# Second attention of a two-block transformer kernel: squares summed by two rounded products, projections further ahead

## The chip, the cores and the metric

The kernel runs on one core of one Trainium2 chip. A core has TensorE (PE), VectorE (DVE), ScalarE (ACT), GpSimd (POOL) and SyncE (SP). The metric is the device time of one execution in microseconds, the median of several runs.

## The reference

The input x has 16 batches of 256 rows of 128. The kernel computes two residual blocks. The second one is attention with l2-normed q and k, followed by a mixture of experts:

```python
x = x + _layernorm(_L0_attn_ref(_layernorm(x), w_qkv, w_out))
x = x + _layernorm(_L0_ffn_ref(_layernorm(x), ...))
# inside _L0_ffn_ref, H = 16 heads of DH = 64, S = 256:
h = layernorm(x, ln_g, ln_b)
q = l2norm((h @ Wq)) * q_scale          # per head
k = l2norm((h @ Wk)) * k_scale
logits = einsum('bhid,bhjd->bhij', q, k) * 10.0, causal mask
out = softmax(logits) @ v ; out = out @ Wo
h = layernorm(out); gate = softmax(h @ gate_w + gate_b)
moe = sum over 8 experts of gate * (gelu(h @ w1 + b1) @ w2 + b2)
return layernorm(moe)
```

`l2norm` divides each row of a head by the root of the sum of its squares plus 1e-12.

## The kernel before

Three stages follow one another: the first attention (up to about 298 us), the second attention (to about 982 us), and the experts. Each engine has its own program, written out by hand in the order in which it runs; an engine waits only on semaphores (names such as `b_k`, counted up by the instruction that produces).

The change is in the second attention. It goes through 16 batches, of which 14 are turns of a hardware loop, and in each batch through NP = 8 pairs of heads; one **step** p below is the work of one turn of `for p in range(NP)` on each engine. A pair's 128 columns are two heads of 64. The pieces, with the engine that does them:

- `b_project_qk` (PE, L728 to L730): q and k of a pair, each as three products of a rounded input and a rounded remainder. `b_project_v` (PE, L742 to L744): v for one token tile.
- `b_squares` (ACT, L1056): the squares of q and k. `b_norms` on PE (L752): their sums over each head, one float32 product 128x512 with a block matrix of ones. `b_norms` on ACT (L1066, L1068): the logarithm and the exponential that make the inverse root `rr`.
- `b_normalize_qk` (DVE, L1355, L1357): q and k times `rr`. `b_scores` (PE, L761, L763).
- `b_maxes` (DVE, L1364, L1367): mask and maximum for one head; `b_exp_head` (ACT, L1074, L1076): its exponentials and sums; `b_sums` (DVE): reciprocals; `b_normalize` (POOL, L407): scaling; `b_turn_probs` (PE, L772), `b_turned` (DVE, L1379), `b_values` (PE, L782), `b_out` (ACT, L1052).

Beside the steps, each batch has **late pieces**: the batch before gets its output projection (PE, L795, 32 products), its statistics, the inverse root of its variance (ACT, L927, L929), its norm, the gate's logits (PE, L806) and the gate itself (DVE, ACT); the batch after gets its input's two layer norms (`b_norm_x`, DVE, steps 0 to 3), its transposition (PE) and two copies (`b_turned_x`, ACT, L1043, L1045). POOL also rounds the experts' weights (L395, L398).

An instruction behind a waiting one on the same engine waits with it; that order is the program's order, in the functions `b_batch`.

## Time and profile before

| | |
|---|---|
| three runs, us | 1382.24, 1387.43, 1378.13 (median 1382.24) |
| profiled execution, us | 1379.58, span 1377.8 |
| mean granted TensorE clock | 0.986 |
| busy over the span | PE 95%, ACT 79%, DVE 75%, POOL 34% |
| second attention, one loop batch | 41.85 us |

The span is from the first to the last instruction of the profiled execution. A busy share is an average over the three stages; ends of matmuls are modelled, so that a PE row can be longer than the time to the start of the next one, which is what counts below. An arrow `<-` in brackets names what ended an engine's idle time.

### The profile page before, as it was taken

Reading aid. Unit: us, or ns where it says so; the run is one execution under the profiler, and the core shown is the slowest. Engines: PE = TensorE matmul, PEld = TensorE weight load, DVE = VectorE, ACT = ScalarE, POOL = GpSimd, SP = SyncE. Lnnn points to the kernel's source line nnn. Section 1 sums busy time; section 2 is a strip of 40 time slices with the busy share of each in tenths; the row PEclk is TensorE's granted clock in tenths of the full one; section 3 lists DMA queues with packets and bytes.
Section 4 is the critical chain, followed back from the end, with each engine's and each line's share of the span. In section 5 each row is a group of like instructions: output and inputs, shape, how many; then the busy total and the mean of one; then the engine's idle time right before and its main releaser. Section 6 shows DMA issues by size and latency. Waiting matters only on the chain.

```text
span 1377.8 us, 28928 instructions
## 1 busy us (share of the span) xinstructions
PE 1305.8 (95%) x9158; PEld 925.3 (67%) x9158; DVE 1035.6 (75%) x3966; ACT 1088.2 (79%) x2709; POOL 462.6 (34%) x571
## 2 busy tenths in 40 slices
PE   5999999979999999999999999999799999999994
PEld 3566666546676766767667676676587877787783
DVE  5688888837777777777877777776367888878886
ACT  2788888869888898888988888987587777777772
POOL 1122332124333444333443333444123233323332
PEclk9999999989999999999999999999899999999997
DMA  2000010000000000000000000000131111111100
GB/s 70 4 4 4 4 65 4 4 17 9 9 4 4 8 8 8 8 0 8 8 8 8 8 0 8 8 0 1 39 80 46 54 54 39 54 54 50 50 23 16
DMA packets 26643, 29.21 MB, mean 21 GB/s; under 512 B 2060, under 2 KB 16966, under 8 KB 26566
## 3 DMA queue, kind: packets, MB, share of 16 engines
q1 hardware_dynamic: 26566, 28.22, 7.2%
q8 instruction: 43, 0.70, 0.2%
q14 instruction: 34, 0.28, 0.1%
HBM read 25.46 MB, written 2.23 MB: 20 GB/s over the span
## 4 chain that ended last, share of the span: by engine, by line
PE 83%; ACT 7%; DVE 6%; issue 3%; POOL 1%; DMA 0%; POOLq 0%; ACTq 0%; SPq 0%; DVEq 0%
PE twin L878 11%; PE twin L889 10%; PE bank L752 9%; PE bank L782 6%; PE twin L772 6%; PE bank L633 5%; PE twin L795 4%; PE twin L564 4%; PE twin L763 3%; PE twin L761 3%; PE twin L558 3%; PE bank L742 3%; PE twin L728 2%; PE twin L729 2%; PE twin L730 2%
## 5 line engine op out<-in xcount | busy, mean ns | idle before, releaser
L407 POOL TENSOR_TENSOR shared<-shared,rblk 128x384 f32<-128x384 f32 x256 | 211.9, 828 | 402.1 <-DVE rblk L1374 402.1
L1141 ACT ACTIVATE twin<-twin,vcols 128x512 f32<-128x512 f32 x256 | 171.5, 670 | 83.3 <-PE twin L878 81.5
L1463 DVE TENSOR_TENSOR hid_lo<-twin,hid_hi 128x512 fp32r<-128x512 f32 x256 | 166.3, 686 | 64.3 <-ACT hid_hi L1148 59.3
L1218 DVE TENSOR_REDUCE nm<-twin 128x4 f32<-128x1024 f32 x128 | 156.7, 1224 | 49.2 <-PE twin L558 42.6
L433 POOL TENSOR_TENSOR khat<-khat,rr 128x512 f32<-128x512 f32 x56 | 72.7, 1299 | 263.1 <-DVE rr L1480 263.1
L1379 DVE COPY shared<-twin 128x384 f32<-128x384 f32 x256 | 142.1, 555 | 12.6 <-PE twin L772 3.2
L1148 ACT CAST hid_hi<-twin 128x512 fp32r<-128x512 f32 x256 | 147.6, 614 | 0.0
L980 ACT ACTIVATE hTres<-twin 128x1024 f32<-128x1024 f32 x128 | 131.6, 1030 | 16.7 <-PE twin L564 16.4
L752 PE MATMUL bank<-sq,blockones 128*128 128x512 f32 x256 | 137.0, 617 | 4.6 <-ACT sq L1056 2.2
L772 PE MATMUL twin<-ident,shared 128*128 128x128 f32 x768 | 132.8, 281 | 3.4 <-POOL shared L407 1.8
L1364 DVE CUSTOM_DVE_ANT_0 shared<-twin,causal 128x128 f32<-128x128 f32 x256 | 73.3, 286 | 77.3 <-issue 76.2
L1076 ACT ACTIVATE shared<-shared,nmax 128x256 f32<-128x256 f32 x256 | 127.5, 498 | 0.0
L1066 ACT ACTIVATE rr<-bank,eps 128x512 f32<-128x512 f32 x128 | 87.9, 687 | 35.6 <-PE bank L752 31.5
L878 PE MATMUL twin<-hc_hi,w_hi 128*128 128x512 f32 x256 | 103.0, 402 | 11.1 <-DVE hid_lo L1463 10.4
L782 PE MATMUL bank<-shared,work 128*64 128x256 f32 (+1 forms) x1024 | 112.2, 340 | 0.7 <-DVE shared L1379 0.7
L1367 DVE CUSTOM_DVE_ANT_0 shared<-twin,causal 128x256 f32<-128x256 f32 x256 | 107.5, 420 | 0.0
L1074 ACT ACTIVATE shared<-shared,nmax 128x128 f32<-128x128 f32 x256 | 102.6, 401 | 1.8 <-DVE nmax L1367 1.8
L761 PEld LDWEIGHTS twin<-khat,qTs 64*128 64x128 f32 x512 | 38.5, 184 | 96.9 <-issue 94.8
L889 PE MATMUL twin<-hid_hi,w_hi 128*128 128x512 f32 x256 | 101.3, 396 | 1.6 <-DVE hid_lo L1463 1.6
L772 PEld LDWEIGHTS twin<-ident,shared 128*128 128x128 f32 x768 | 84.5, 140 | 26.4 <-issue 23.3
L878 PE MATMUL twin<-hc_lo,w_hi 128*128 128x512 f32 x256 | 101.3, 396 | 0.0
L889 PE MATMUL twin<-hid_lo,w_hi 128*128 128x512 f32 x256 | 101.3, 396 | 0.0
(176 smaller groups left out, 3293.4 us busy)
## 6 DMA issues: line engine op xcount, KB each, us to landing
work<-gates_t SPq DMA_DIRECT2D x64, 256.0 KB, 3.2
fin<-in_L_ffn_w SPq DMA_DIRECT2D x16, 256.0 KB, 2.8
out<-fin SPq DMA_DIRECT2D x8, 256.0 KB, 2.4
xres<-in_L_attn_x SPq DMA_DIRECT2D x3, 512.0 KB, 7.0
stk<-nmT SPq DMA_DIRECT2D x64, 8.0 KB
wqkvo<-in_L_ffn_Wq SPq DMA_DIRECT2D x1, 512.0 KB, 3.8
wqkvo<-in_L_ffn_Wk SPq DMA_DIRECT2D x1, 512.0 KB, 4.6
wqkvo<-in_L_ffn_Wv SPq DMA_DIRECT2D x1, 512.0 KB, 5.3
```

Source lines behind the costliest of these rows:

```text
L407: nc.gpsimd.tensor_tensor(pr, pr, rblk[:, p % 2, t, :].unsqueeze(2).broadcast_to([P, 3, P]), ALU.mult).then_inc(b_pn, 1)
L752: nc.tensor.matmul(N2[:, :], blockones[:, :], sq[:, :, :].rearrange("p a s -> p (a s)"), start=True, stop=True).then_inc(b_n_ps, 1)
L772: last = nc.tensor.transpose(T2[:, n * P:(n + 1) * P], prob2[:, h % 4, n * P:(n + 1) * P], ident[:, :])
L782: last = nc.tensor.matmul(OV2[t * D2:(t + 1) * D2, j * P:S], vpair[:, p % 8, j, t * D2:(t + 1) * D2], prob2T[:, p % 2, t, 2 * j * P:(2 + j ...
L878: last = nc.tensor.matmul(HB[c][:, :], w[:, e, c * P:(c + 1) * P], h[:, ch % 2, :], start=(i == 0), stop=(i == 2))
L889: last = nc.tensor.matmul(EB[s % 2][:, :], w[:, e * FC + c, :], h[:, s % 2, c, :], start=(c == 0 and i == 0), stop=(c == FC - 1 and i == 2))
L980: nc.scalar.activation(probT[:, slot:slot + 2, :, :].rearrange("p h j s -> p (h j s)"), ST2[u % 2][:, :], ACT.Exp).then_inc(a_exp, 1)
L1141: nc.scalar.activation(HB[c][:, :], HB[c][:, :], ACT.Gelu_apprx_tanh, bias=vcols[:, b1_at:b1_at + 1], scale=1.0).then_inc(c_gelu, 1)
L1148: nc.scalar.copy(hid_hi[:, s % 2, c, :], HB[c][:, :]).then_inc(c_hi, 1)
L1218: nc.vector.tensor_reduce(dst, src[:, :].rearrange("p (t i s) -> p t i s", t=2, i=ST), X_AXIS, ALU.max, negate=True).then_inc(a_max, 1)
L1379: nc.vector.tensor_copy(prob2T[:, p % 2, t, :], T2[:, 0:3 * P]).then_inc(b_pT, 1)
L1463: nc.vector.tensor_tensor(hid_lo[:, s % 2, c, :], HB[c][:, :], hid_hi[:, s % 2, c, :].bitcast(F32), ALU.subtract).then_inc(c_lo, 1)
```

## The change

The sums of squares are made by two products of rounded operands instead of one float32 product: DVE rounds the squares (`b_high_squares`), POOL makes the remainder (`b_low_squares`), and PE multiplies both by a rounded matrix of ones. q and k are projected three pairs ahead (two before), and the sums are made two pairs ahead (one before). The rounded input of a batch has two buffers, so a loop turn holds two batches. The reciprocals of a head are one instruction instead of two, and POOL scales a head in two instructions instead of one. Orders change on PE, ACT and DVE.

```diff
+        blocks = sb("blocks", [P, P], F32R)
...
+        xT_at = (nc.sbuf_base + 31) // 32 * 32
         xT = sb("xT", [P, 2, S])
+        sq_lo = over("sq_lo", xT_at, [P, 2 * S], F32R)
...
-        hT_hi, hT_lo = (over(f"hT_{n}", work_at + (3 * H2 * D2 + i * S) * 4, [P, S], F32R) for i, n in enumerate(("hi", "lo")))
+        hT_hi, hT_lo = ([over(f"hT_{n}0", work_at + (3 * H2 * D2 + i * S) * 4, [P, S], F32R)] for i, n in enumerate(("hi", "lo")))
+        sq_hi = over("sq_hi", work_at + (3 * H2 * D2 + 2 * S) * 4, [P, 2 * S], F32R)
...
+        onat_at = (nc.sbuf_base + 31) // 32 * 32
         onat = sb("onat", [P, ST, P])
+        hT_hi.append(over("hT_hi1", onat_at, [P, S], F32R))
+        oT_at = (nc.sbuf_base + 31) // 32 * 32
         oT = sb("oT", [P, S])
+        hT_lo.append(over("hT_lo1", oT_at, [P, S], F32R))
...
-        rblk = sb("rblk", [P, 2, 2, 3])
+        rblk = sb("rblk", [P, 2, 2, ST])
...
                 for t in range(2):
-                    if more and p == NP - 3 and t == 1:
+                    if more and p == 4 and t == 0:
                         b_low_hT(b + 1)
                     h = 2 * p + t
                     pool.wait_ge(b_rec, b * H2 + (h + 1))
-                    pr = prob2[:, h % 4, :].rearrange("q (n s) -> q n s", n=3)
-                    nc.gpsimd.tensor_tensor(pr, pr, rblk[:, p % 2, t, :].unsqueeze(2).broadcast_to([P, 3, P]),
-                                            ALU.mult).then_inc(b_pn, 1)
+                    for i, cols in enumerate((slice(0, P), slice(P, 3 * P))):
+                        pr = prob2[:, h % 4, cols]
+                        last = nc.gpsimd.tensor_tensor(pr, pr, rblk[:, p % 2, t, i:i + 1].broadcast_to([P, (i + 1) * P]), ALU.mult)
+                    last.then_inc(b_pn, 1)
                     if keep and p == 6 and t == 0:
                         b_keep_input(b - 1)
...
-                nc.gpsimd.tensor_tensor(hT_lo[:, :], hT[:, :], hT_hi[:, :].bitcast(F32), ALU.subtract).then_inc(b_hT_lo, 1)
+                nc.gpsimd.tensor_tensor(hT_lo[b % 2][:, :], hT[:, :], hT_hi[b % 2][:, :].bitcast(F32), ALU.subtract).then_inc(b_hT_lo, 1)
+
+            def b_low_squares(n):
+                pool.wait_ge(b_sq_hi, n + 1)
+                if n >= 1:
+                    pool.wait_ge(b_n_ps, n)
+                nc.gpsimd.tensor_tensor(sq_lo[:, :], sq[:, :, :].rearrange("p a s -> p (a s)"), sq_hi[:, :].bitcast(F32),
+                                        ALU.subtract).then_inc(b_sq_lo, 1)
...
+            for n in range(3):
+                b_low_squares(n)
             for b in range(NB):
                 for p in range(NP):
+                    if b * NP + p + 3 < NB * NP:
+                        b_low_squares(b * NP + p + 3)
...
-                    pe.wait_ge(b_ln, b * NP - 1)
+                    pe.wait_ge(b_ln, b * NP - 2)
...
             def b_norms(b, p, start, after_x):
                 if after_x:
                     pe.wait_ge(b_hT_hi, b + 2)
-                pe.wait_ge(b_sq, b * NP + (p + 1))
+                pe.wait_ge(b_sq_lo, b * NP + (p + 1))
+                if start:
+                    pe.wait_ge(s_blocks, 1)
                 if not start:
                     pe.wait_ge(b_ln, b * NP + p)
-                nc.tensor.matmul(N2[:, :], blockones[:, :], sq[:, :, :].rearrange("p a s -> p (a s)"),
-                                 start=True, stop=True).then_inc(b_n_ps, 1)
+                nc.tensor.matmul(N2[:, :], blocks[:, :], sq_hi[:, :], start=True, stop=False)
+                nc.tensor.matmul(N2[:, :], blocks[:, :], sq_lo[:, :], start=False, stop=True).then_inc(b_n_ps, 1)
...
-            def b_batch(b, first, last_batch):
+            def b_batch(b, half, first, last_batch):
...
-                    if more:
-                        b_norms(nb, np_, False, p == NP - 2 and not last_batch)
                     b_scores(b, p, first)
                     if ahead:
-                        b_project_v(ab, ap, first and p < 3)
+                        b_project_v(ab, ap, (half + p // (NP - 2)) % 2, first and p < 3)
+                    if not first or p >= 2:
+                        b_turn_probs(*back(b, p, 2), 1, False)
+                    if p < NP - 3 or not last_batch:
+                        b_project_qk(*ahead_of(b, p, 3), (half + p // (NP - 3)) % 2)
+                    if ahead:
+                        b_norms(ab, ap, False, p == NP - 4 and not last_batch)
                     if turn:
                         b_turn_probs(*back(b, p, 1), 0, first and p == 1)
-                    if ahead:
-                        b_project_qk(ab, ap)
-                    if p == NP - 3 and not last_batch:
-                        b_turn_x(b + 1, False)
+                    if not first and p == 2:
+                        b_epilogue(b - 1, p)
                     if not first or p >= 2:
                         if ahead:
                             pe.wait_ge(b_v, ab * NP + (ap + 1))
                         b_values(*back(b, p, 2), first and p == 2)
-                    if turn:
-                        b_turn_probs(*back(b, p, 1), 1, False)
-                    if not first:
+                    if p == 3 and not last_batch:
+                        b_turn_x(b + 1, False)
+                    if not first and p != 2:
...
+            b_norms(0, 1, False, False)
+            b_project_qk(0, 2, 0)
+            b_batch(0, 0, True, False)
+            with pe.Fori(0, NB // 2 - 1) as two:
+                b_batch(two * 2 + 1, 1, False, False)
+                b_batch(two * 2 + 2, 0, False, False)
+            b_batch(NB - 1, 1, False, True)
...
                                      scale=vcols[:, R_G:R_G + 1])
-                nc.scalar.activation(hT_hi[:, :], N2[:, 0:S], ACT.Identity, bias=vcols[:, R_B:R_B + 1],
+                nc.scalar.activation(hT_hi[half][:, :], N2[:, 0:S], ACT.Identity, bias=vcols[:, R_B:R_B + 1],
...
             def b_squares(b, p):
                 act.wait_ge(b_qk_ps, b * NP + (p + 1))
+                if not isinstance(b, int) or b * NP + p >= 1:
+                    act.wait_ge(b_sq_lo, b * NP + p)
                 nc.scalar.activation(sq[:, :, :], QK2[p % 2][:, :].rearrange("p (a s) -> p a s", a=2), ACT.Square).then_inc(b_sq, 1)
...
+                if t == 1 and (not first or p >= 2):
+                    act.wait_ge(b_t, b * H2 + (h - 3))
...
-            def b_batch(b, first, last_batch):
+            def b_batch(b, half, first, last_batch):
...
                     ahead = p < NP - 2 or not last_batch
                     ab, ap = (b, p + 2) if p < NP - 2 else (b + 1, p + 2 - NP)
-                    if not first or p >= 3:
-                        b_out(*((b, p - 3) if p >= 3 else (b - 1, p - 3 + NP)), first)
-                    if more:
-                        b_norms(nb, np_)
+                    if ahead:
+                        b_load_v(ab, ap)
+                    b_exp_head(b, p, 0, first)
+                    if p < NP - 3 or not last_batch:
+                        b_squares(*((b, p + 3) if p < NP - 3 else (b + 1, p + 3 - NP)))
+                    if ahead:
+                        b_norms(ab, ap)
                     if not first:
                         b_epilogue_early(b - 1, p)
-                    if ahead:
-                        b_load_v(ab, ap)
-                    b_exp_head(b, p, 0)
-                    if not first:
                         b_epilogue_mid(b - 1, p)
                     if p in (0, 2) and not last_batch:
                         b_rsqrt(p // 2, b + 2)
-                    if ahead:
-                        b_squares(ab, ap)
-                    if p == NP - 3 and not last_batch:
-                        b_turned_x(b + 1)
-                    b_exp_head(b, p, 1)
+                    if not first or p >= 2:
+                        b_out(*((b, p - 2) if p >= 2 else (b - 1, p - 2 + NP)), first)
+                    if p == 3 and not last_batch:
+                        b_turned_x(b + 1, 1 - half)
+                    b_exp_head(b, p, 1, first)
...
+
+            dve.wait_ge(s_const, 6)
+            nc.vector.tensor_copy(blocks[:, :], blockones[:, :]).then_inc(s_blocks, 1)
...
+            def b_high_squares(b, p):
+                dve.wait_ge(b_sq, b * NP + (p + 1))
+                if not isinstance(b, int) or b * NP + p >= 1:
+                    dve.wait_ge(b_n_ps, b * NP + p)
+                nc.vector.tensor_copy(sq_hi[:, :], sq[:, :, :].rearrange("p a s -> p (a s)")).then_inc(b_sq_hi, 1)
...
-                nc.vector.reciprocal(rblk[:, p % 2, t, 0:2], sums[:, p % 2, t, :])
-                nc.vector.reciprocal(rblk[:, p % 2, t, 2:3], sums[:, p % 2, t, 1:2]).then_inc(b_rec, 1)
+                nc.vector.reciprocal(rblk[:, p % 2, t, :], sums[:, p % 2, t, :]).then_inc(b_rec, 1)
...
+                    if more:
+                        b_normalize_qk(nb, np_)
+                    b_maxes(b, p, 0)
+                    if not first or p >= 2:
+                        b_turned(*((b, p - 2) if p >= 2 else (b - 1, p - 2 + NP)), 1)
+                    if not first or p >= 1:
+                        b_sums(pb, pp, 1)
+                    b_maxes(b, p, 1)
+                    if p < NP - 3 or not last_batch:
+                        b_high_squares(*((b, p + 3) if p < NP - 3 else (b + 1, p + 3 - NP)))
+                    b_sums(b, p, 0)
+                    if not first or p >= 1:
+                        b_turned(pb, pp, 0)
                     if not first:
                         b_epilogue_early(b - 1, p, link)
-                    if p in (0, 2) and not last_batch:
+                    if p == 0 and not last_batch:
                         b_norm_x(b + 1, p, link)
-                    if not first or p >= 1:
-                        b_sums(pb, pp, 1)
-                    b_maxes(b, p, 0)
-                    b_maxes(b, p, 1)
-                    if not first or p >= 1:
-                        b_turned(pb, pp, 0)
-                    b_sums(b, p, 0)
-                    if more:
-                        b_normalize_qk(nb, np_)
-                    if not first or p >= 1:
-                        b_turned(pb, pp, 1)
                     if not first:
                         b_epilogue_late(b - 1, p, link)
-                    if p in (1, 3) and not last_batch:
-                        b_norm_x(b + 1, 1 if p == 1 else 3, link)
-
+                    if p == 1 and not last_batch:
+                        b_norm_x(b + 1, 1, link)
+                        b_norm_x(b + 1, 2, link)
+                    if p == 2 and not last_batch:
+                        b_norm_x(b + 1, 3, link)
+
...
+            with dve.Fori(0, NB // 2 - 1) as two:
+                for half in range(2):
+                    link = Link(dve, b_link, two * (2 * B_LINKS) + (half * B_LINKS + n_first))
+                    b_batch(two * 2 + (1 + half), link, False, False)
+                    assert link.n == B_LINKS, (link.n, B_LINKS)
```

Two places show how the order moves. In DVE's program of a loop batch, step 1, where the next batch's input is normed (`tmp<-xres`) and its statistics are taken (`BN_STATS`, `BN_AGGR`). Before, from the scaling of q and k of the next pair:

```order
L1355 SCALAR_TENSOR_TENSOR qTs<-twin,qks,rr 128x256
L1357 TENSOR_TENSOR khat<-twin,rr 128x256
L1379 COPY shared<-twin 128x384
L1182 REGISTER_ALU
L1184 TENSOR_SCALAR tmp<-xres,mv,rstd 128x128 x2
L39 REGISTER_ALU
L1174 BN_STATS bst<-tmp 128x6 x2
L39 REGISTER_ALU
L478 MEMSET pad 128x1
L1178 BN_AGGR mv<-bst 128x2 x2
L1373 RECIPROCAL rblk<-sums 128x2
L1374 RECIPROCAL rblk<-sums 128x1
```

After the change, from the new cast of the squares to the scaling of q and k:

```order
L1399 CAST sq_hi<-sq 128x512
L1415 RECIPROCAL rblk<-sums 128x2
L1420 COPY shared<-twin 128x384
L1218 REGISTER_ALU
L1220 TENSOR_SCALAR tmp<-xres,mv,rstd 128x128 x2
L39 REGISTER_ALU
L1210 BN_STATS bst<-tmp 128x6 x2
L39 REGISTER_ALU
L499 MEMSET pad 128x1
L1214 BN_AGGR mv<-bst 128x2 x2
L1391 SCALAR_TENSOR_TENSOR qTs<-twin,qks,rr 128x256
L1393 TENSOR_TENSOR khat<-twin,rr 128x256
```

The scaling of q and k (`qTs`, `khat`) stood before the norm and the statistics; now it stands behind them, as the first piece of the next step.

In ACT's program of a loop batch, step 3, around the inverse root of the variance of the batch before (`rstd`, waiting on `b_mv2`). Before, it stood between the two heads' exponentials, and the copies of the turned input stood two steps later:

```order
L1061 COPY work<-bank 128x2x128 [waits b_v_ps]
L1072 REGISTER_ALU
L1074 ACTIVATE shared,sums<-shared,nmax 128x128 [waits b_m]
L1076 ACTIVATE shared,sums<-shared,nmax 128x256
L927 ACTIVATE rstd<-mv,epsln 128x2 [waits b_mv2]
L929 ACTIVATE rstd<-rstd 128x2 [waits b_lnv2]
L1056 ACTIVATE sq<-twin 128x512 [waits b_qk_ps]
L1072 REGISTER_ALU
L1074 ACTIVATE shared,sums<-shared,nmax 128x128 [waits b_m]
L1076 ACTIVATE shared,sums<-shared,nmax 128x256
```

After the change:

```order
L1087 ACTIVATE sq<-twin 128x512 [waits b_sq_lo,b_qk_ps]
L1097 ACTIVATE rr<-bank,eps 128x512 [waits b_n_ps]
L1099 ACTIVATE rr<-rr 128x512 [waits b_ln]
L956 ACTIVATE rstd<-mv,epsln 128x2 [waits b_mv2]
L958 ACTIVATE rstd<-rstd 128x2 [waits b_lnv2]
L1080 REGISTER_ALU
L1081 COPY work<-bank 128x256 [waits b_pv]
L1072 ACTIVATE hT<-bank,vcols 128x256 [waits b_hT_ps]
L1074 ACTIVATE hT_hi_53<-bank,vcols 128x256
L1103 REGISTER_ALU
L1107 ACTIVATE shared,sums<-shared,nmax 128x128 [waits b_t,b_m]
L1109 ACTIVATE shared,sums<-shared,nmax 128x256
```

The inverse root now stands behind the logarithm and the exponential of the sums, ahead of the copy of the output; the two copies of the turned input follow, and the second head's exponentials come last.

## Rows read from the trace of the kernel before

**Rows 1.** Windows, one loop batch: length, then busy PE, PEld, DVE, ACT, POOL; PE clock.

```profile
646.99:688.84 41.85, 41.70 (x306) 28.89 (x306) 31.51 (x172) 36.16 (x115) 16.54 (x21) 1.00 0.02 6
```

**Rows 2.** Chain that ended last: start us, us, what; output projection, then one expert product.

```profile
646.99 3.57 PE twin L795 x32
...
991.73 2.80 PE twin L889 x12
```

**Rows 3.** Timeline of PE, one pair step: start us, us, engine, line, operation.

```profile
842.19 1.02 PE L752 MATMUL bank<-sq,blockones 128*128 128x512 f32 x2
843.14 0.49 PE L761 MATMUL twin<-khat,qTs 64*128 64x128 f32 x4
...
844.00 0.39 PE L742 MATMUL bank<-wqkv_hi,hT_hi 128*128 128x256 f32 x1
...
844.46 0.49 PE L772 MATMUL twin<-ident,shared 128*128 128x128 f32 x3
844.70 0.36 PE L728 MATMUL twin<-hT_hi,wqkv_hi 128*128 128x256 f32 x1
...
845.59 0.87 PE L782 MATMUL bank<-shared,work 128*64 128x256 f32 x8
...
846.87 1.13 PE L752 MATMUL bank<-sq,blockones 128*128 128x512 f32 x2
```

**Rows 4.** Timeline of ACT, one pair step with two extra pieces.

```profile
661.05 0.69 ACT L1066 ACTIVATE rr<-bank,eps 128x512 f32<-128x512 f32 x1 [0.53 <-PE bank L752]
661.77 0.64 ACT L1068 ACTIVATE rr<-rr 128x512 f32<-128x512 f32 x1
662.31 0.55 ACT L1084 ACTIVATE h2T<-twin,vcols 128x256 f32<-128x256 f32 x1
662.76 0.36 ACT L1061 COPY work<-bank 128x256 f32<-128x256 f32 x1
663.01 0.41 ACT L1074 ACTIVATE shared<-shared,nmax 128x128 f32<-128x128 f32 x1
...
663.90 0.59 ACT L1056 ACTIVATE sq<-twin 128x512 f32<-128x512 f32 x1
664.37 0.57 ACT L1043 ACTIVATE hT<-bank,vcols 128x256 f32<-128x256 f32 x1
...
665.27 0.41 ACT L1074 ACTIVATE shared<-shared,nmax 128x128 f32<-128x128 f32 x1
```

**Rows 5.** Windows of ACT: the two instructions of one inverse root.

```profile
678.35:678.77 0.42, 0.39 (x4) 1.00 0.00 0
```

**Rows 6.** Windows of DVE: input's norm, statistics, logits, gates, q/k scaling, one head's maxima.

```profile
684.77:685.40 0.63, 0.59 (x4) 1.00 0.00 0
685.40:686.09 0.69, 0.65 (x6) 1.00 0.00 0
665.47:666.29 0.82, 0.70 (x4) 1.00 0.00 0
670.81:671.59 0.78, 0.58 (x5) 1.00 0.00 0
688.04:688.88 0.84, 0.80 (x4) 1.00 0.00 0
686.77:687.33 0.56, 0.56 (x8) 1.00 0.00 0
```

**Rows 7.** Groups by line: busy us, mean ns | idle before. Turned copy, 512-wide subtraction.

```profile
L1379 DVE COPY shared<-twin 128x384 f32<-128x384 f32 x256 | 142.1, 555 | 12.6 <-PE twin L772 3.2
L398 POOL TENSOR_TENSOR w_lo<-fin,w_hi 128x512 fp32r<-128x512 f32 x16 | 20.6, 1288 | 0.0
```

**Rows 8.** Timeline of PE: the gate's logits of one batch.

```profile
832.26 0.51 PE L806 MATMUL twin<-gw_sb,h2T 128*128 128x8 f32 x4
```

**Rows 9.** Timeline of POOL and DVE where both work in the expert stage.

```profile
1051.80 1.30 POOL L433 TENSOR_TENSOR khat<-khat,rr 128x512 f32<-128x512 f32 x1 [4.26 <-DVE rr L1480]
1051.83 1.29 DVE L484 TENSOR_SCALAR rs_t<-rs_v 128x4 int32<-128x4 int32 x1
```

More of the change, by code:

```diff
@@ L718, in b_turn_x, with b_project_qk @@
                 last.then_inc(b_hT_ps, 1)
-            def b_project_qk(b, p):
+            def b_project_qk(b, p, half):
+                x_hi, x_lo = hT_hi[half], hT_lo[half]
                 if p == 0:
@@ L727, in b_project_qk, with b_project_v @@
                     dst = QK2[p % 2][:, a * S:(a + 1) * S]
[L728 to L730 removed]
+                    nc.tensor.matmul(dst, wqkv_hi[:, a, w], x_hi[:, :], start=True, stop=False)
+                    nc.tensor.matmul(dst, wqkv_hi[:, a, w], x_lo[:, :], start=False, stop=False)
+                    last = nc.tensor.matmul(dst, wqkv_lo[:, a, w], x_hi[:, :], start=False, stop=True)
                 last.then_inc(b_qk_ps, 1)
[L733 removed]
+            def b_project_v(b, p, half, early):
+                x_hi, x_lo = hT_hi[half], hT_lo[half]
                 if not early:
@@ L815, in ahead_of @@
                 return (b, p + n) if p + n < NP else (b + 1, p + n - NP)
-            def b_batch(b, first, last_batch):
+            def b_batch(b, half, first, last_batch):
                 for p in range(NP):
-                    more = p < NP - 1 or not last_batch
-                    nb, np_ = (b, p + 1) if p < NP - 1 else (b + 1, 0)
                     turn = not first or p >= 1
@@ L1039, in _, with b_turned_x @@
             a_rsqrt(2, NB)
-            def b_turned_x(b):
+            def b_turned_x(b, half):
                 act.wait_ge(b_hT_ps, b + 1)
@@ L1044, in b_turned_x @@
                                      scale=vcols[:, R_G:R_G + 1])
-                nc.scalar.activation(hT_hi[:, :], N2[:, 0:S], ACT.Identity, bias=vcols[:, R_B:R_B + 1],
+                nc.scalar.activation(hT_hi[half][:, :], N2[:, 0:S], ACT.Identity, bias=vcols[:, R_B:R_B + 1],
                                      scale=vcols[:, R_G:R_G + 1]).then_inc(b_hT_hi, 1)
             def b_out(b, p, first):
-                if p == 0 and not first:
+                if p == 0 and (not isinstance(b, int) or b > 0):
                     act.wait_ge(b_y, b)
@@ L1125, in _ @@
             b_load_v(0, 1)
-            b_batch(0, True, False)
-            with act.Fori(1, NB - 1) as b:
-                b_batch(b, False, False)
-            b_batch(NB - 1, False, True)
-            for p in range(NP - 3, NP):
+            b_norms(0, 1)
+            b_squares(0, 2)
+            b_batch(0, 0, True, False)
+            with act.Fori(0, NB // 2 - 1) as two:
+                b_batch(two * 2 + 1, 1, False, False)
+                b_batch(two * 2 + 2, 0, False, False)
+            b_batch(NB - 1, 1, False, True)
+            for p in range(NP - 2, NP):
                 b_out(NB - 1, p, False)
@@ L1444, in _ @@
             b_sums(NB - 1, NP - 1, 1)
+            b_turned(NB - 1, NP - 2, 1)
             b_turned(NB - 1, NP - 1, 0)
```

37 lines of the change are left out of this document (14 added, 23 removed).

## The prediction

> **What bounds the kernel now.** I first looked for the stretch that the change touches. Its loop batch repeats every 41.85 us, and in it PE is busy 41.70 us, ACT 36.16, DVE 31.51 and POOL 16.54, at full TensorE clock [rows 1]. So PE is the bound there; the reader should see that ACT is not far behind. The chain of waits says the same: it stays on PE and passes once a batch through the output projection, 3.57 us [rows 2], which returns 14 times more in that view at the same interval.
>
> Next the step. From one sums' product to the next PE takes 4.68 us [rows 3]: sums 0.95 (842.19 to 843.14), scores 0.86, v 0.46, a turn 0.24, q and k 0.89, then values (0.87) and the second turn. In the ACT rows the distance between starts is what counts: logarithm 0.72, exponential 0.54 before ACT is free and 0.64 until its result is out, v copy 0.25, a head's exponentials 0.89, squares 0.47 (result after 0.59) [rows 4]. With an output copy at 0.25 (the v copy's size) and a second head at 0.89, ACT works 4.01 us a step. DVE needs 0.84 to scale q and k and 0.56 for a head's maxima [rows 6].
>
> **The change, part by part.** *Removed:* one float32 product of 0.95 us. *Added in its place:* two rounded ones; 12 rounded 128x512 products take 2.80 us [rows 2], so two take 0.47. PE saves 0.48 a step, and its step becomes 4.2. If nothing else happened, a batch would take 41.85 - 8 x 0.48 = 38.0.
>
> *Added on DVE:* a cast of 512 columns a step. The trace has none from SBUF to SBUF; it is bounded by half of the two 128-wide operations of 0.63 us [rows 6], 0.3, and by the 384-wide copy from PSUM, 0.555 [rows 7], stretched to 512, 0.74. I take 0.4, nearer the first, which has the same source. The Trainium skill (VectorE: DVE Perf Modes, "Mode 2×_2P") says that a single-source operation within SBUF handles two elements a cycle; the estimate at its 0.96 GHz is 0.27 plus a start, and the sum by it would fall by some 4 us.
>
> *Added on POOL:* a subtraction of 512 columns a step, 1.29 us [rows 7], ahead of the scaling of both heads, and the scaling in two pieces. Eight times 1.29 on 16.54 busy of 41.85 leaves POOL a third free, and a scaled head is now turned most of a step later than it is scaled: hidden. If that cover went, PE's second turn would wait for it. The shorter reciprocals (one instead of two) lie beside other work: nothing.
>
> *Moved:* DVE now begins a step with the scaling of q and k, whose `rr` ACT has just made, and only then takes the maxima for which ACT waits. That closes a ring in which PE has no part: head exponentials 0.89, squares 0.47, logarithm 0.72, exponential 0.64, scaling 0.84, maxima 0.56 = 4.12, with two hand-overs of 0.03 (the gap between logarithm and exponential [rows 4]) **4.2 us a step**. PE and the ring are thus level, ACT just below. Before, the sums stood a whole step ahead of the scores and the scaling was the tail of the step, so the late pieces had room.
>
> What of the late pieces now? Behind the squares' start, DVE is done at 0.59 + 0.40 + 0.08 + 0.55 (cast, small reciprocal, copy) = 1.62, and `rr` is there at 0.47 + 0.72 + 0.64 = 1.83. So **0.2 us of late work is free, the rest lengthens the ring**, and there is no later slack to recover it. Per batch:
>
> - Step 0: statistics 0.69 [rows 6] end at 2.31; ACT, free at 1.73, waits 0.58 and does its inverse root, 0.42 [rows 5]; less ACT's own slack of some 0.15: +0.85.
> - Steps 1 and 2: from head 0 of step 1, DVE comes free at 0.89 + 1.62 + norm and statistics 1.32 = 3.83; scaling 0.84; then PE: q and k 0.89, sums 0.47, turn 0.24, output projection 3.57, values 0.87, scores 0.86, v 0.46, and ACT's copy 0.25: 12.3 for two steps, against 8.4: +4.0 (3.57 of it the projection itself).
> - Step 1 again: the norm reads SBUF. Where POOL is at work such an operation waits: one on four columns took 1.29 us beside a POOL operation of 1.30 that began 0.03 earlier [rows 9]. Here POOL's 1.29 begins when the cast ends, at 1.88, and the norm comes at 2.51: 0.66 of waiting, some 0.3 more for its second half: +1.0.
> - Step 3: the same 0.58 and 0.42, then both copies of the turned input, 0.90 [rows 4], in front of head 1: +1.75.
> - Step 5: PE ends the step with the gate's logits, which wait for ACT's copy (0.55 behind the exponential, at 3.17); logits 0.51 [rows 8], scores 0.86, v 0.46, copy 0.25: 5.3, +1.1.
> - Step 6: logits 0.82, ACT's small exponential 0.2 (estimate, half an inverse root), gate 0.78 [rows 6], scaling and maxima: 5.7, +1.5.
>
> Sum: 8 x 4.2 + 10.2 = **43.8 a batch, 1.95 more than now**; 14 loop batches make +27. The start gains two POOL subtractions before the first scores, +3; the first and the last batch lack part of the late pieces and I leave them. 1379.6 of the profiled execution + 30 = 1410. That execution is 2.7 us under the median, too little to change it. **Predicted 1410 us**, its own range 1393 to 1432: the cast at 0.74 adds 0.3 in each of four steps, +17; hand-overs I left out add; collisions that do not happen take off 14.
>
> **The rivals.**
>
> *A: PE stays the bound, faster.* It asks that the late pieces cost nothing beyond the projection. For it: PE is the engine without slack now, and the loss is the sum of hand-worked waits. Against it: the ring's order stands in the program, and only 0.2 us is free. Batch 38.0, times 15.5 with the ends: 1380 - 60 = 1320; with 1.5 us a batch of late pieces 1343. It decides by whether the late pieces outside the projection cost under 2 us a batch. Chance 0.22.
>
> *B: half of it, no change.* The late pieces cost 4.7 instead of 6.6 us beside the projection, say without the collision and with ACT's waits overlapped: 33.6 + 3.57 + 4.7 = 41.85, 1380 to 1385. Chance 0.20.
>
> *C: POOL holds up each cast, slower still.* A scaling estimated at 1.29 x 384/512 = 0.97 starts some 0.6 us after the head's maxima and ends at 1.6, while the squares are ready at 1.48. If the two pieces run longer, every cast waits 0.3 us or more, and the ring has only 0.2: 8 x 0.3 x 14 = +34, 1444. It decides by whether scaling ends after 1.7. Chance 0.12. The rule behind it is the Trainium skill's (SBUF — State Buffer, "SBUF: two separate sides"): VectorE in a two-port mode and GpSimd exclude one another for the whole instruction, which the 1.29 us of [rows 9] agrees with.
>
> *D: the two products cost PE as much as the one,* because the remainder arrives too late. Then PE's 4.68 remains under the late pieces, 1425 or more. A whole step lies between subtraction and product: 0.03, counted with slower.
>
> **How the numbers follow.** The forecast has 0.43. What a measurement of this kernel tells from no change is about 1%, 14 us, so 1368 and 1396 are the bounds. Faster: A and an edge of B, 0.26. Same: the rest of B and the forecast's lower edge, 0.21. Slower: 0.53. The range reaches down into A to 1348, leaving some 0.13 of it, and up to 1440 through half of C, leaving 0.06.
>
> **What would show it.** PE's sums: two products of 0.23 each per pair; two of 0.45 would refute the saving. The loop batch, from projection to projection, at 43.8; 38 to 39.5 would be A, 46 or more C. ACT idle before its inverse root waiting for DVE's statistics, in steps 0 and 3; if that wait is under 0.2 us, the step 0 and 3 terms are wrong. DVE's 128-wide norms in step 1 longer than 0.6 us each; at 0.3 the collision is wrong. PE idle before the scores of step 6, on ACT's copy. The cast's mean: 0.3 to 0.5; above 0.7 is C. POOL busy near 30 us a batch. If a plain step stays at 4.6, the ring is longer than I summed, and the forecast too low.

## The result, and the profile after

The changed kernel takes **1431.11 us** (median; 1430.07 to 1436.87), the kernel before 1380.28 beside it: ratio **1.038**, 95% interval 1.035 to 1.041. The forecast was 1410, its own range 1393 to 1432. Slower was the likeliest case; 21 us are still to be explained.

The page of the changed kernel, its first part (busy us, share of the span, instructions), and then its shares of the chain that ended last:

```profile
PE 1266.0 (89%) x9158; PEld 937.7 (66%) x9158; DVE 1088.2 (76%) x3839; ACT 1079.9 (76%) x2709; POOL 659.1 (46%) x955
...
PE 51%; ACT 21%; DVE 17%; issue 9%; POOL 1%; DVEq 0%; ACTq 0%; POOLq 0%
```

The same shares of the kernel before:

```profile
PE 83%; ACT 7%; DVE 6%; issue 3%; POOL 1%; DMA 0%; POOLq 0%; ACTq 0%; SPq 0%; DVEq 0%
```

PE lost the chain: its share fell from 83 to 51%, ACT's and DVE's rose from 7 and 6 to 21 and 17%, and 9% is "issue", in which an engine waits for nothing that the profile shows.

Windows of three loop batches of the changed kernel, from output projection to output projection, as in [rows 1]:

```profile
585.44:631.88 46.44, 40.39 (x307) 30.38 (x306) 34.54 (x164) 35.73 (x115) 28.93 (x45) 0.96 0.02 7
631.88:676.01 44.13, 38.63 (x306) 29.42 (x306) 35.44 (x164) 35.61 (x115) 28.74 (x45) 1.00 0.02 7
676.01:722.20 46.19, 38.83 (x306) 29.40 (x306) 34.36 (x164) 35.63 (x115) 28.93 (x45) 1.00 0.02 7
```

PE's busy time fell from 41.70 [rows 1] to 38.63, 3.07 of the 3.84 that were forecast (8 x 0.48), and no engine is busy more than that, yet the batch is longer. And **batches alternate**: 44.1, near the forecast's 43.8, and 46.3.

A plain step (pair 6), timeline rows; what counts is the distance from start to start. POOL's and PE's rows are left out but for the two products:

```profile
659.77 0.40 ACT L1107 ACTIVATE shared<-shared,nmax 128x128 f32<-128x128 f32 x1 [0.93 <-DVE nmax L1409]
...
660.05 0.40 PE L777 MATMUL bank<-sq_hi,blocks 128*128 128x512 f32 x1
...
660.29 0.39 PE L778 MATMUL bank<-sq_lo,blocks 128*128 128x512 f32 x1
...
660.66 0.57 ACT L1087 ACTIVATE sq<-twin 128x512 f32<-128x512 f32 x1
...
661.14 0.67 ACT L1097 ACTIVATE rr<-bank,eps 128x512 f32<-128x512 f32 x1
...
661.27 0.43 DVE L1399 CAST sq_hi<-sq 128x512 fp32r<-128x512 f32 x1 [0.43 <-ACT sq L1087]
...
661.84 0.63 ACT L1099 ACTIVATE rr<-rr 128x512 f32<-128x512 f32 x1
...
662.51 0.48 DVE L1391 SCALAR_TENSOR_TENSOR qTs<-twin,qks,rr 128x256 f32<-128x256 f32 x1 [0.28 <-ACT rr L1099]
...
663.25 0.28 DVE L1406 CUSTOM_DVE_ANT_0 shared<-twin,causal 128x128 f32<-128x128 f32 x1
...
663.92 0.40 ACT L1107 ACTIVATE shared<-shared,nmax 128x128 f32<-128x128 f32 x1
```

This is the ring: head 0's exponentials 0.89, squares 0.48, logarithm 0.70, exponential 0.67, scaling 0.74, maxima 0.67, and at 663.92 the next head 0: 4.15 us. The two products stand 0.24 apart, and the next product on PE starts at 660.52, so together they take 0.47 in place of 0.95, as forecast. Keep the 0.43 us that DVE waits in front of its cast in mind.

### The profile page after: what moved, and what is told of

Read it like the earlier page. It is cut to its first block, busy times and chain, and to the rows that moved or that the text cites. A ratio compares the mean times of both kernels' runs of the same rounds, so it can differ in the third digit from the quotient of the medians.

```text
span 1429.5 us, 29595 instructions
## 1 busy us (share of the span) xinstructions
PE 1266.0 (89%) x9158; PEld 937.7 (66%) x9158; DVE 1088.2 (76%) x3839; ACT 1079.9 (76%) x2709; POOL 659.1 (46%) x955
## 4 chain that ended last, share of the span: by engine, by line
PE 51%; ACT 21%; DVE 17%; issue 9%; POOL 1%; DVEq 0%; ACTq 0%; POOLq 0%
PE twin L907 11%; PE twin L918 10%; PE bank L654 5%; ACT shared L1109 5%; PE twin L820 4%; ACT shared L1107 4%; ACT sq L1087 4%; PE twin L585 4%; PE twin L579 3%; DVE shared L1420 2%; ACT rr L1097 2%; PE twin L627 2%; PE bank L661 1%; DVE khat L1393 1%; DVE tmp L1220 1%
## 5 line engine op out<-in xcount | busy, mean ns | idle before, releaser
L417 POOL TENSOR_TENSOR shared<-shared,rblk 128x128 f32<-128x128 f32 (+1 forms) x512 | 247.9, 507 | 202.8 <-DVE rblk L1415 202.7
L430 POOL TENSOR_TENSOR sq_lo<-sq,sq_hi 128x512 fp32r<-128x512 f32 x128 | 162.7, 1271 | 58.7 <-DVE sq_hi L1399 58.7
L797 PE MATMUL twin<-ident,shared 128*128 128x128 f32 x768 | 127.9, 276 | 5.2 <-DVE shared L1420 2.6
L750 PE MATMUL twin<-hT_hi,wqkv_hi 128*128 128x256 f32 x256 | 85.5, 334 | 48.0 <-DVE khat L1393 42.6
L1399 DVE CAST sq_hi<-sq 128x512 fp32r<-128x512 f32 x128 | 65.4, 511 | 63.3 <-ACT sq L1087 60.0
L797 PEld LDWEIGHTS twin<-ident,shared 128*128 128x128 f32 x768 | 95.6, 142 | 25.4 <-POOL shared L417 4.5
L907 PE MATMUL twin<-hc_hi,w_lo 128*128 128x512 f32 x256 | 101.7, 397 | 0.0
```

The lines of the kernel that those rows point to most:

```text
L417: last = nc.gpsimd.tensor_tensor(pr, pr, rblk[:, p % 2, t, i:i + 1].broadcast_to([P, (i + 1) * P]), ALU.mult)
L430: nc.gpsimd.tensor_tensor(sq_lo[:, :], sq[:, :, :].rearrange("p a s -> p (a s)"), sq_hi[:, :].bitcast(F32), ALU.subtract).then_inc(b_sq_lo, 1)
L797: last = nc.tensor.transpose(T2[:, n * P:(n + 1) * P], prob2[:, h % 4, n * P:(n + 1) * P], ident[:, :])
L907: last = nc.tensor.matmul(HB[c][:, :], w[:, e, c * P:(c + 1) * P], h[:, ch % 2, :], start=(i == 0), stop=(i == 2))
```

## Where the 46.3 come from: the turn of the loop

Around the end of a second batch (same trace):

```profile
708.59 0.48 DVE L1391 SCALAR_TENSOR_TENSOR qTs<-twin,qks,rr 128x256 f32<-128x256 f32 x1 [2.26 <-issue]
...
709.46 0.39 PE L750 MATMUL twin<-hT_hi,wqkv_hi 128*128 128x256 f32 x1 [1.61 <-DVE khat L1393]
...
709.73 0.37 ACT L1092 COPY work<-bank 128x256 f32<-128x256 f32 x1 [2.00 <-issue]
```

`rr` was ready at 706.59 and v's product at 707.52; DVE and ACT both stand without a reason that the trace names, in the first instruction of the loop body, once in two batches. Four experiments tell whether that is the turn.

**Straight code.** On PE, ACT and DVE alike:

```
-            with act.Fori(0, NB // 2 - 1) as two:
-                b_batch(two * 2 + 1, 1, False, False)
-                b_batch(two * 2 + 2, 0, False, False)
+            for b in range(1, NB - 1):
+                b_batch(b, b % 2, False, False)
```

> The changed kernel with its 14 loop batches written out one behind the other, so that PE, ACT and DVE have no loop turn left; nothing else differs. Theory (a turn of the long loop costs time): in the trace of the changed kernel DVE and ACT stand for 2.0 to 2.3 us with nothing to wait for at each of the seen turns, and batches take 44.1 and 46.4 us in alternation. Without turns all batches take 44.1, seven times 2.3 us go, and the time is 1415 (1411 to 1420). Rival (the second batch of a pair is longer for a reason of its own, such as the second set of rounded input): batches still alternate, 1431. Second rival (the stop is the fetching of code that has not run yet): straight code is new everywhere, so stops come all along, 1440 or more.

Measured: **1414.73 us**, as expected (ratio to the kernel before 1.025, 1.019 to 1.030). All batches are alike:

```profile
663.07:707.12 44.05, 38.61 (x306) 29.38 (x306) 34.48 (x164) 35.56 (x115) 28.92 (x45) 1.00 0.03 7
```

The total is 16 us less, and the turns are 14 of them: from its first q and k product to the first product of the experts the second attention takes 737.0 us in the loop and 723.1 here, which is six jumps back of 2.2 us each and 0.6 more. The rest lies ahead of it: the second attention begins at 295.53 us in the loop and at 290.90 here. The edit does not touch what stands before, and why it begins earlier is not shown; in the traces of these versions it begins between 290.9 and 305.6 us. So totals of two versions differ by some us for reasons that are not theirs; batches, even to 0.1 us within a trace, are the finer measure.

**The same for the kernel before**, as a control: `for b in range(1, NB - 1): b_batch(b, False, False)`.

> The kernel before with its loop batches written out, nothing else: the counterpart to the straight version of the changed kernel. Theory (a turn costs only where the loop is long; one batch a turn shows no stop): 1380 to 1387 as before. Rival (straight code by itself saves or costs time, and the straight versions owe a part of their time to that): more than 8 us from the kernel before on either side.

Measured: 1382.60, ratio 0.999 (0.996 to 1.002). Straight code by itself gives nothing.

**The kernel before with two batches a turn** on the three engines:

```
-            with pe.Fori(1, NB - 1) as b:
-                b_batch(b, False, False)
+            with pe.Fori(0, NB // 2 - 1) as two:
+                b_batch(two * 2 + 1, False, False)
+                b_batch(two * 2 + 2, False, False)
```

> The kernel before with two batches a loop turn on PE, ACT and DVE, nothing else of the change. Theory (the turn of a long loop costs 2 us on DVE and ACT each): a stop of 2.0 to 2.3 us shows on DVE and ACT once in two batches where the kernel before has none; PE is the bound there and DVE and ACT have some 1 us of room in a step, so 0.8 to 1.5 us a turn reach the end: 1386 to 1391. Rival (the turn costs only in the new order, since the loop body of before is as long for each engine as it matters): 1380, no stop in the trace.

Measured: 1414.45, ratio **1.023** (1.018 to 1.029), 28 us above the kernel before beside it (1386.06), where 6 to 11 were expected. One turn in its timeline:

```profile
693.37 0.49 DVE L1176 BATCH_NORM_STATS2 bst<-xres 128x6 f32 x2 [3.77 <-issue]
...
696.07 0.52 PE L772 MATMUL twin<-ident,shared 128*128 128x128 f32 x3 [2.96 <-DVE shared L1381]
```

Windows of the same version: the 7 us behind the stop, the batch with the turn, the one after it:

```profile
696.00:703.00 7.00, 6.65 (x35) 4.58 (x36) 4.27 (x22) 5.42 (x19) 2.48 (x3) 0.76 0.00 1
661.11:707.90 46.79, 43.41 (x307) 30.16 (x306) 31.51 (x172) 36.39 (x115) 16.55 (x21) 0.96 0.02 6
707.90:749.78 41.88, 41.73 (x307) 28.93 (x306) 31.42 (x172) 36.18 (x115) 16.56 (x21) 1.00 0.02 6
```

DVE stands 3.77 us, longer than in the new order; PE then stands 2.96, and after that it has 7 us at a granted clock of 0.76 of 2.4 GHz, which gives away another 7 x 0.24 = 1.7: together 4.7 of the 4.9 by which this batch is longer. The expectation had the stop too short and left the clock out.

**Two batches a turn on one engine alone**, the same edit on DVE, on ACT, on PE.

> The kernel before with two batches a loop turn on DVE alone; PE and ACT keep one. Theory (each engine stops by the length of its own loop body): DVE stands some 3.8 us at every second batch as in the version with two on all three engines, and PE loses 4.9 us a turn: 1410 to 1415. Rival (the stop needs the three engines to turn at one time, their code being fetched together): shorter stops, 1385 to 1400.

> The kernel before with two batches a loop turn on ACT alone. ACT executes fewer instructions in a batch than DVE (115 against 172 shown). Theory (own body length): a stop of ACT of about 2 us as in the changed kernel, of which ACT's room of 0.6 to 1 us takes a part: 1.0 to 1.5 us a turn, 1388 to 1392. Rival (ACT's stop in the changed kernel came from DVE's): no stop, 1380 to 1385.

> The kernel before with two batches a loop turn on PE alone, which executes 306 products a batch. Theory (own body length, on any engine): PE, which has no room, loses the whole stop, 2 to 4 us a turn: 1395 to 1410. Rival (PE runs ahead in its code, or its loop was too long with one batch already): 1380 to 1385.

Measured: DVE alone **1415.78** (two runs; ratio 1.025, 1.015 to 1.035), ACT alone 1379.22 (0.9995), PE alone 1382.53 (1.0015). DVE came out as the theory had it, ACT and PE as the rival had it, with no stop. The waits of DVE in the version with two batches on DVE alone (total us, times, longest):

```profile
DVE bst L1174 <- issue: 22.5, 6, 4.0
```

The row of the instruction queue (packets, MB, share) in the page of that version:

```profile
q14 instruction: 72, 0.59, 0.1%
```

The same row of the version with two batches on ACT alone, where no engine stops:

```profile
q14 instruction: 35, 0.29, 0.1%
```

And of the changed kernel, where two engines stop:

```profile
q14 instruction: 108, 0.88, 0.2%
```

The kernel before has 34 packets there, 2 of them from 380 to 940 us; the version with two batches on DVE has 39 from 390 to 960 us. DVE's loop alone makes the whole loss, so it is a matter of an engine's own loop, and with each engine that stops some 37 packets of code come in again. Packets alone are no sign of a stop, though: the straight version has 69 and none. Counted in the programs, DVE's loop body has 213 instructions with one batch (no stop) and 423 with two (stop); ACT's 224 with two batches in the old order (no stop) and 256 in the new one (stop); PE's 565 with two (no stop). The traces show more of them on ACT, 288 and 320 a turn, as an exponential with its sum is two there. The Trainium skill (Runtime: NRT & Kernel Launch, "Instruction fetch mechanics") describes such a stop: an engine's code streams through a small memory, which is larger for PE, and a branch taken to a place that is no longer in it waits for a fetch. These runs agree in kind, with 2.0 to 4.0 us a turn. That the stop is a fetch is read from the packets and was not tried by itself; nor was it tried which length decides.

## Where the 44.1 come from: order, not work

What remains is 44.05 against 41.85. Is that the ring with the late pieces in it, as the forecast had it, or the work and the contention of three engines that are now busier?

**The ring opened by one move.**

```
-                    if more:
-                        b_normalize_qk(nb, np_)
                     b_maxes(b, p, 0)
+                    if more:
+                        b_normalize_qk(nb, np_)
```

> The changed kernel with one call moved on DVE: the maxima of the first head stand ahead of the scaling of q and k instead of behind it. Theory (the ring of head exponentials, squares, logarithm, exponential, scaling, maxima sets the plain step of 4.2 us and leaves late pieces 0.2 us of room): the ring is opened; what is left, squares, logarithm, exponential, scaling, q and k product, squares, is 0.47 + 0.72 + 0.64 + 0.84 + 0.89 = 3.6 us, so a plain step stays at 4.2 by PE, while late pieces of DVE and ACT are absorbed in part: batches 41 to 42.5 in place of 44.1, time 1390 to 1408. Rival (the new order is bounded by the sum of work of DVE and ACT and their contention, not by this order): 1425 to 1435. Second rival (the q and k product now comes later and ACT's squares wait for it in every step, 0.6 us): 1450 or more.

Measured: **1534.83**, ratio 1.111, where the theory had 1390 to 1408. The second rival's wait is there, and more. A plain step of it:

```profile
614.20 0.39 PE L750 MATMUL twin<-hT_hi,wqkv_hi 128*128 128x256 f32 x1 [0.58 <-DVE khat L1393]
...
615.02 0.39 PE L777 MATMUL bank<-sq_hi,blocks 128*128 128x512 f32 x1
...
615.21 0.60 ACT L1087 ACTIVATE sq<-twin 128x512 f32<-128x512 f32 x1 [0.64 <-PE twin L752]
...
615.90 0.87 PE L807 MATMUL bank<-shared,work 128*64 128x256 f32 x8
...
616.70 0.49 PE L786 MATMUL twin<-khat,qTs 64*128 64x128 f32 x4
...
617.66 0.29 DVE L1406 CUSTOM_DVE_ANT_0 shared<-twin,causal 128x128 f32<-128x128 f32 x1 [0.19 <-issue]
...
618.22 0.48 DVE L1391 SCALAR_TENSOR_TENSOR qTs<-twin,qks,rr 128x256 f32<-128x256 f32 x1
...
619.09 0.39 PE L750 MATMUL twin<-hT_hi,wqkv_hi 128*128 128x256 f32 x1
```

From q/k product to q/k product 4.89 us: the product 0.82, sums with the turn behind them 0.88, values 0.80, scores 0.96, maxima 0.56, scaling and hand-over 0.87. My expectation opened one ring and did not look for the next: with the scaling behind the maxima, and so behind the scores, it hangs on PE's own order, because PE makes q and k in the middle of a step. The squares wait 0.64 on top. The order in the change avoids this ring; it has the other instead.

**The products alone**, in the old order: cast and subtraction added to the kernel before, sums one pair ahead as ever.

```
-                nc.tensor.matmul(N2[:, :], blockones[:, :], sq[:, :, :]...)
+                nc.tensor.matmul(N2[:, :], blocks[:, :], sq_hi[:, :], start=True, stop=False)
+                nc.tensor.matmul(N2[:, :], blocks[:, :], sq_lo[:, :], start=False, stop=True)
...
                     b_sums(b, p, 0)
+                    b_high_squares(*((b, p + 2) if p < NP - 2 else (b + 1, p + 2 - NP)))
...
+                    if t == 1:
+                        b_low_squares(b * NP + p + 2)
```

> The kernel before with the two rounded products, VectorE's cast and POOL's subtraction, and nothing else of the change: its order, its loop of one batch a turn, q and k two pairs ahead and sums one ahead stay. Theory (a step is what its longest ring makes it): the cast and the subtraction come between squares and sums, and the ring through sums 0.47, scores 0.86, maxima 0.56, head exponentials 0.89, squares 0.59, cast 0.43, subtraction 1.27 is 5.1 us with hand-overs, in place of PE's 4.68, so 128 steps cost some 55 us: 1435 (1425 to 1460 if POOL's scaling of a head goes first). Rival (the products save what they save wherever the sums stand, the remainder is ready in time): 1320 to 1345.

Measured: **1592.47**, ratio 1.149. Again the direction held and the ring was longer than I had written it:

```profile
749.52 0.50 PE L770 MATMUL bank<-sq_hi,blocks 128*128 128x512 f32 x1 [1.82 <-POOL sq_lo L409]
...
750.29 0.69 ACT L1086 ACTIVATE rr<-bank,eps 128x512 f32<-128x512 f32 x1 [1.59 <-PE bank L771]
...
751.96 0.41 ACT L1094 ACTIVATE shared<-shared,nmax 128x128 f32<-128x128 f32 x1
...
752.85 0.58 ACT L1076 ACTIVATE sq<-twin 128x512 f32<-128x512 f32 x1
...
753.29 0.83 POOL L421 TENSOR_TENSOR shared<-shared,rblk 128x384 f32<-128x384 f32 x1 [2.94 <-DVE rblk L1403]
...
753.46 0.93 DVE L1386 CAST sq_hi<-sq 128x512 fp32r<-128x512 f32 x1 [0.26 <-ACT sq L1076]
...
754.48 1.26 POOL L409 TENSOR_TENSOR sq_lo<-sq,sq_hi 128x512 fp32r<-128x512 f32 x1 [0.36 <-DVE sq_hi L1386]
...
755.79 0.50 PE L770 MATMUL bank<-sq_hi,blocks 128*128 128x512 f32 x1 [1.81 <-POOL sq_lo L409]
```

A step takes 6.27. In the old order ACT makes logarithm, exponential and the v copy (1.67) ahead of head 0, so the squares come behind them too; that stands in [rows 4] and I left it out. And the cast takes 0.93 instead of 0.43 where POOL's scaling began 0.17 before it. The new order is thus no ornament: in the old one, placed like this, the products cost 206 us.

**POOL's subtraction cut short.** `w = slice(0, 4 if n >= 1 else 2 * S)` on its three operands: the kernel leaves out the remainder of all but 4 of 512 columns.

> The changed kernel with POOL's subtraction of the rounded squares cut to 4 of 512 columns from the second pair on, so that the remainder's product adds stale numbers; POOL's work in a step falls by about 1.2 us, the order stays. Theory (POOL's work costs only where DVE meets it: the two norms of step 1 at 1.3 and 1.2 us in place of 0.6, the gate's pieces, part of the casts): 1.0 to 1.6 us a batch, 1409 to 1417. Rival (POOL holds up each cast and each step): plain steps fall under 4.1 and the time under 1400. Second rival (the long norms are not on the path): 1431.

Measured: 1422.95, 8 us less than the changed kernel; 1409 to 1417 were expected. The total hides a part: the second attention takes 722.6 us in place of 737.0, but begins at 305.55: the granted clock was 0.66, 0.69 and 0.50 in the three stretches of 10 us from 260 on, where the changed kernel has 1.00. The shorter batches take 43.3 and the longer 45.5, 0.8 less each. Two places show where. From sums to sums, step 1 takes 5.17 in place of 5.62; the norms stand in it. Groups of DVE by line from 500 to 900 us (busy us, mean ns of one), the changed kernel:

```profile
L1220 DVE TENSOR_SCALAR tmp<-xres,mv,rstd 128x128 f32 x18 | 12.1, 710 | 0.0
```

The same line here:

```profile
L1221 DVE TENSOR_SCALAR tmp<-xres,mv,rstd 128x128 f32 x18 | 8.0, 482 | 0.0
```

The other place is step 4, 4.42 in place of 4.77. In it PE makes q and k of the next batch's first pair, and for that it waits 0.26 us for the remainder of that batch's input (`hT_lo`), which POOL makes behind its subtraction. In the straight version:

```profile
678.41 0.74 POOL L424 TENSOR_TENSOR hT_lo<-hT,hT_hi 128x256 fp32r<-128x256 f32 x1
...
679.21 0.38 PE L750 MATMUL twin<-hT_hi,wqkv_hi 128*128 128x256 f32 x1
```

So POOL's work is worth 0.8 us a batch, not the 2.2 that were to be explained, and no plain step waits for POOL (rival C): it takes 4.25 here too.

**The late pieces moved, the step kept.** In the straight version each engine keeps the changed kernel's order of a step; what comes once a batch has another place, DVE's pieces in the gap that it has ahead of the cast, ACT's behind what they wait for by a step or more (stats 0, norm 0 and stats 1 now belong to the batch two or three ahead, the gate to one batch further back):

```
 DVE, at the end of a step, ahead of the scaling
-  0: stats 0   1: norm 0, stats 1   2: norm 1   3: stats 2, norm 2   6: logits, gate
 DVE, between the first head's maxima and the cast
+  0: norm 1   1: logits   2: norm 0   3: norm 2   5: gate   6: stats 1   7: stats 0   (2, end: stats 2)
 ACT
-  0: inverse root 0   2: inverse root 1   3: inverse root 2, turned x   5: h2T   6: gate's exponential
+  1: turned x, inverse root 0   2: gate's exponential, inverse root 2   4, end: h2T   7, end: inverse root 1
 PE
-  2: projection behind the second turn   3: turn x   4: turn h2n   5: logits
+  2: turn x, projection ahead of the second turn   4: turn h2n   7: logits
```

> The straight version of the changed kernel in which every engine keeps the changed kernel's order of a step, and only the pieces that come once a batch stand elsewhere: DVE's norms, statistics and gate in the gaps behind the first head's maxima or ahead of the cast instead of at a step's end, and spread over more steps; ACT's inverse roots, turned input and h2T a step or more behind what they wait for; the projection ahead of the second turn; the gate's logits two steps later. Theory (the ring of 4.24 us a step stands, and all above it in a batch of 44.1 us is late pieces that lengthen it): 8 x 4.24 + 3.57 + 0.5 = 38 us with every late piece hidden, 39 with some left; 15 batches some 5 us shorter than 44.06, so 1415 - 75 = 1340 (1330 to 1355). Rival (the step order itself keeps DVE and ACT too busy for the late pieces, wherever they stand, and only another step order frees them): 1390 to 1415.

Measured: **1341.56**, ratio to the kernel before 0.968 (0.962 to 0.973); 73 us less than the straight version with the same instructions (the second attention 640.2 us in place of 723.1). A batch of it:

```profile
669.88:708.47 38.59, 38.15 (x306) 29.33 (x306) 34.78 (x164) 35.24 (x116) 28.73 (x44) 1.00 0.03 8
```

PE is busy 38.15 of 38.59. The ring of 4.2 is level with PE's step, as the forecast said, and costs by itself at most the 1.6 us by which a batch is shorter in the order that follows; 5.5 us of the 44.05 were late work standing in it.

**Another order of the step as well.** Two versions in straight code, the calls of each engine listed in a table; the late pieces have other places too. In the second, ACT makes v copy, squares, logarithm, exponential, output copy and then both heads' exponentials; PE: sums, turn, values, scores, turn, v, q and k.

> The changed kernel straight, with the same instructions in another order on all four engines: on PE a step is v, q and k of the pair two ahead, sums one ahead, turn, values four pairs behind, scores, turn; ACT makes squares, logarithm and exponential in one stretch between the heads' exponentials; DVE scales q and k at the step's end, two pairs ahead, behind both maxima; late pieces (norms, inverse roots, gate) are spread over other steps, up to two batches later. Theory (only the order, by its rings and late waits, holds the batch at 44.1 us): with rings opened PE is the bound again, 8 times (0.86 + 0.46 + 0.24 + 0.89 + 0.47 + 0.24 + 0.87) + 3.57 + 1.1 = 37 us a batch, 38 with some waits; 15 batches 6 us shorter than in the straight version: 1415 - 90 = 1325 (1315 to 1345). Rival (the work itself and its contention, DVE and ACT busy 35 to 36 us a batch and POOL meeting DVE, holds it): 41 to 44 us a batch, 1370 to 1415.

> As the other reordered version, with another order: on PE sums, turn, values, scores, turn, v, q and k three pairs ahead with sums one step later; on DVE cast, turned head, scaling, maxima of the first head, turned head, both reciprocals, maxima of the second. Theory (order alone): PE again the bound at 37 to 38.5 us a batch, 1320 to 1345. Rival (work and contention): 1370 to 1415.

Measured: 1335.68 (ratio 0.964, 0.959 to 0.970) and **1314.17** (ratio **0.951**, 0.945 to 0.957), the second under the 1320 to 1345 that were expected. A batch of the second version:

```profile
655.29:692.30 37.01, 36.71 (x306) 29.05 (x306) 34.54 (x165) 35.01 (x115) 29.70 (x45) 1.00 0.03 9
```

DVE's wait for the squares from 500 to 900 us (total us, times, longest) in the changed kernel:

```profile
DVE sq_hi L1399 <- ACT sq L1087: 27.7, 69, 0.9
```

with late pieces moved:

```profile
DVE sq_hi L1395 <- ACT sq L1100: 7.2, 17, 1.0
```

and in this version:

```profile
DVE sq_hi L1394 <- ACT sq L1099: 0.6, 2, 0.5
```

With both heads behind the logarithm the same ring runs over two steps, worked out from [rows 4] and [rows 6] and not measured: 2 x 0.89 + 0.26 + 0.47 + 0.72 + 0.64 + 0.84 + 0.56 = 5.3 for two, 2.6 a step, and PE (4.0 a step and 4.7 of late pieces) is the bound with room around it. DVE's gap ahead of the cast, 0.43 in a plain step and unused in the change, is filled. This version, slightly under what A (PE the bound) was given, beats both kernels.

## Why the prediction was right or wrong, point by point

Steps from sums' product to sums' product, forecast beside the straight version, which has no turns in it:

| step | forecast | measured |
|---|---|---|
| plain (7) | 4.2 | 4.23 |
| 0 | 5.05 | 5.13 |
| 1 and 2 | 13.3 | 13.27 |
| 3 | 5.95 | 5.59 |
| 4 | 4.2 | 4.70 |
| 5 | 5.3 | 5.44 |
| 6 | 5.7 | 5.70 |
| batch | 43.8 | 44.06 |

The forecast's steps add up to 43.7; its 43.8 has +4.0 where 12.3 - 8.4 is 3.9.

- **Wrong: "14 loop batches make +27".** It takes all batches as equal, and leaves out that a turn now holds two. The turns cost 14 of the 21 us that were missing; with 44.06 for 43.8, another 3.6; the rest is spread over the start, the end and the experts. That 1431 still lies within 1393 to 1432 is luck: the upper end stood for a cast of 0.74 and for hand-overs left out, and the cast took 0.51 in the mean. The diff showed the loop; of [rows 1] I used the length and not what keeps it at 41.85 from batch to batch. The Trainium skill's rule on branches, named above, would have been a rival of its own.
- **Right: the ring and PE's saving.** 4.15 to 4.26 for 4.2; products of 0.24 each, so rival D is out.
- **Right in kind: late pieces lengthen the ring.** ACT waits 0.55 for DVE's statistics (0.58 forecast), PE 0.8 for the gate's h2T. Moving these pieces and nothing else took 5.5 us a batch away. Step 3's term was 0.4 too large, and step 4, which had none, lost 0.5 by two pieces left out of the forecast: PE turns h2n in it, 0.36, and waits 0.26 for POOL's `hT_lo`.
- **Too large: the collision, 1.0.** The norm's two pieces did take 1.34, but with POOL's subtraction cut short step 1 lost only 0.45; the rest of the 0.8 a batch is step 4's.
- **Near: the cast, 0.4.** Undisturbed 0.43; the mean is 0.51, as some meet POOL.
- **Rival A** lost by its condition: the late pieces cost 6.9 us a batch beside the projection, not under 2. The reordered versions show that the condition was one of place and not of work. **Rival C**: POOL delays some casts but no plain step; the time is near C's for another reason.

## What to carry to other kernels

Write down every ring of an order, those through each engine, before moving a call: both of my own moves that looked at one ring were off by more than a hundred microseconds. When engines are all under 90% busy and the batch is longer than any, look where once-a-batch pieces stand against the longest ring, and put them where the trace shows the engine waiting. Before doubling a loop body, compare the time of alternate iterations, and look at the rows "issue" in the first instructions of the loop body; the instruction queue's packets can support that, but not replace it.

## What the runs showed of the hardware that I had not expected

- A loop turn was free or cost 2.0 to 4.0 us, and which of them went with the length of the engine's own loop: DVE with 423 instructions 3.6 to 4.0 in the old order, with 213 nothing; ACT with 256 2.0, with 224 nothing; PE with 565 nothing.
- A stop of 3 us on PE was followed by 7 us with a granted clock of 0.76 in the mean: 0.99, 0.50, 0.65 and 1.00 in windows of 2 us from 696 on, so from 698 to 700 it is the lower level, 1.2 GHz. In the changed kernel three of six turns show it too: behind the one at 618 us, where PE stood 1.50, the clock fell; behind the one at 708, where it stood 1.61, it is 1.00 throughout. The length of the stop alone does not tell which. Windows of 2 us of the changed kernel, the clock being the third number from the end:

```profile
616.00:618.00 2.00, 1.15 (x8) 0.71 (x6) 0.09 (x1) 1.17 (x6) 1.52 (x3) 1.00 0.03 8
618.00:620.00 2.00, 1.22 (x7) 1.22 (x8) 2.00 (x13) 0.85 (x4) 0.09 (x1) 0.79 0.03 8
620.00:622.00 2.00, 2.00 (x8) 1.24 (x9) 1.21 (x7) 1.81 (x5) 1.33 (x3) 0.50 0.00 0
```

- A cast of 0.43 us took 0.93 beside a POOL operation of 0.83 that began 0.17 earlier, so it ended 0.27 behind it: the wait for the whole operation that the Trainium skill (SBUF — State Buffer, "SBUF: two separate sides") describes.
